# One program without a barrier, gate weights applied per slot, and results added in memory by the scatter

## The chip, the cores and the metric

The kernel runs on one core of one Trainium2 chip. Its time is device microseconds (us) of one execution, and the figure compared is the median over runs. TensorE multiplies, VectorE (DVE), ScalarE (ACT) and GpSimd (POOL) do the elementwise work, and SyncE (SP) issues most transfers; indirect transfers are issued by GpSimd.

## The reference, cut to what matters

The input x has 2 x 1024 tokens of 512 values. Three stages follow one another, each with a residual:

```
x = x + 0.5 * ffn(layernorm(x), gate_w, expert_w, expert_b)     # mixture 1
x = x + mixer(layernorm(x), W_in, conv_w, A_log, dt_bias, ...)  # state-space mixer
x = x + 0.5 * ffn(layernorm(x), gate_w, expert_w, expert_b)     # mixture 2, same weights
# ffn:
logits = einsum('td,ed->te', xf, gate_w)          # 8 experts
top_w, top_i = top_k(logits, 2); top_w = softmax(top_w)
out[t] = sum over its 2 experts e of gate * (xf[t] @ expert_w[e] + expert_b[e])
# mixer:
zxbcdt = (h @ W_in + b_in) * mup;  z, xBC, dt = split(zxbcdt)
xBC = silu(causal_conv4(xBC) + conv_b);  x, B, C = split(xBC)
dt = softplus(dt + dt_bias);  a = exp(-dt * exp(A_log))
states = scan(a, dt * x * B);  y = states . C + D * x
y = groupnorm(y * silu(z)) * norm_w;  return y @ W_out + b_out
```

## The kernel before

The 2048 tokens are 16 tiles of 128 (NT), or four quarters of four tiles (NQ, QT). The residual stream `xres` stays in SBUF for the whole kernel. There is no scheduler: every engine's instructions run in the order in which the program writes them, and semaphores tie the engines together.

**A mixture** (`Mix`, turn 0 and 1). Tokens are normalised on DVE, stored to a DRAM table `xn_rows`, turned on TensorE and multiplied with the gate weights. `choose` and `route` (DVE) pick two experts for each token and sort the 4096 (token, expert) pairs into 39 slot tiles of 128 rows; a slot tile belongs to one expert. `m.table` holds the token of each slot, `m.place` the DRAM row its result goes to, `m.emap_i` the expert of each tile. Then a loop of 39 tiles, with three buffers of each kind (U = 3):

- GpSimd (`expert_pool`) gathers 128 rows of `xn_rows` into `xg` and, five tiles behind, scatters a finished tile `y_sb` to `pair_rows`;
- TensorE turns the tile (L530) and makes 12 products of 512 columns (L541: float32 as high and low parts, three products for each of four slices);
- ScalarE copies the turned tile as the high part (L592), DVE makes the low part (`low`, L753) and adds the bias to the product (`result`, L762).

SyncE, once all scatters have landed, loads `pair_rows` back as two 4 MB halves, first and second choice of every token (`pick_up`, L444), and DVE adds each half, times its gate weight, to `xres` (`combine`, L784: 32 instructions). After mixture 1 DVE also takes the statistics of all 16 tiles there (L913), and the first block of the program ends with a barrier (L943). After mixture 2 `xres` is stored to the output as it is finished (L481).

In mixture 1 the split expert weights are also stored to DRAM, 16 transfers of 1 MB (`keep_experts`, L436), while the slot loop starts; in mixture 2 GpSimd loads them back (`fetch_expert`, L430), four experts ahead of the loop and four (2 to 5) between its first gathers.

**The mixer's opening**, all of it before the steady loop over 8 groups x 4 quarters: DVE normalises (L397), TensorE turns (L416), the high and low parts are made (L1895 on ScalarE, L1972 on DVE), then TensorE makes the time steps (`dt_products`, L1055) and for each quarter four tiles of B and C (`bc_tile`, L1068), which ScalarE takes out of PSUM (`bc_take`), DVE convolves (`convolve_bc`, L1403), ScalarE puts through silu (`bc_silu_part`), and TensorE multiplies (`bc_products`, L1085). In the last quarter stand the softplus of the time steps and the decays (`time_step`, `decays`). Then the weights of the first group are loaded (`load_w`, L1563), split, and the steady loop begins (first product L1105 of tile XA; a mark of every later block is L1132).

## Time and profile before

| | us |
|---|---|
| median of 3 runs (1339.52 to 1341.41) | 1339.58 |
| the profiled execution's own time | 1342.69 |
| its span, first to last instruction | 1340.7 |
| TensorE busy | 1128.1 (84%) |
| DVE busy | 1011.1 (75%) |

Times in rows are us from the start of the span. "Idle before <-X" is how long the engine stood still before a group and who released it. TensorE's busy share is an average over stages: between 230 and 272 and after 1305 it does nothing at all. "SPq" and "POOLq" are instructions that issue transfers.

### The profile page before, as it was taken

What the parts mean: (1) busy time and instruction counts of PE and PEld (TensorE: products, weight loads), DVE (VectorE), ACT (ScalarE), POOL (GpSimd) and SP (SyncE); (2) the same over time, 40 slices, a digit from 0 to 9 for tenths busy, and PEclk for the clock granted to TensorE, in tenths of its full rate; (3) what the DMA queues carried; (4) which work ended last, traced back from release to release, by engine and by line L of the source; (5) the groups of instructions that cost most, each with busy time, mean ns of one, the idle gap of its engine ahead of it and who ended that gap; (6) DMA issues with size and microseconds to landing.
All of it is one profiled execution on the core that took longest, in us unless ns stands there. A gap on an engine that the chain in (4) does not pass through costs nothing.

```text
span 1340.7 us, 26540 instructions
## 1 busy us (share of the span) xinstructions
PE 1128.1 (84%) x7827; PEld 906.5 (68%) x7828; DVE 1011.1 (75%) x1620; ACT 544.9 (41%) x1248; POOL 332.9 (25%) x284
## 2 busy tenths in 40 slices
PE   5758997078768999999999999999999997499980
PEld 5636786056647787778777777777787784378860
DVE  6663333898868999998998999999989997533436
ACT  2501111036844655454645555545555455111110
POOL 1034563071001121212112112111121122256640
PEclk9999999588979999999999999999999998699995
DMA  9559654613466342433333433334324325885439
GB/s 356 212 211 409 218 163 134 227 42 110 159 204 153 84 131 80 114 88 113 104 97 94 120 92 97 104 107 110 88 93 122 85 75 193 312 318 164 164 119 374
DMA packets 111936, 209.15 MB, mean 156 GB/s; under 512 B 13710, under 2 KB 40954, under 8 KB 107542
## 3 DMA queue, kind: packets, MB, share of 16 engines
q1 hardware_dynamic: 96832, 150.86, 36.0%
q0 software_dynamic: 14784, 57.68, 12.3%
q8 instruction: 21, 0.34, 0.1%
q14 instruction: 21, 0.17, 0.0%
q10 hardware_dynamic: 278, 0.10, 0.0%
HBM read 145.67 MB, written 62.91 MB: 156 GB/s over the span
## 4 chain that ended last, share of the span: by engine, by line
PE 39%; DVE 24%; issue 9%; DMA 4%; ACT 2%; DVEq 1%; POOL 1%; SPq 0%; ACTq 0%; POOLq 0%
PE bank L1199 10%; PE bank L1105 10%; PE bank L541 7%; DVE x_c L1403 6%; PE bank L1132 3%; DVE x_c L1486 2%; DVE wts L1425 2%; DVE xres L1477 2%; PE bank L1117 2%; PE bank L1068 2%; DVE xres L784 2%; PE bank L1162 1%; PE bank L530 1%; DVE state L1467 1%; DMA pair_rows<-mix_y_sb,mix_place 1%
## 5 line engine op out<-in xcount | busy, mean ns | idle before, releaser
L1105 PE MATMUL bank<-xn_hi,w_hi 128*128 128x512 f32 x512 | 207.7, 406 | 12.8 <-DVE w_lo L1385 12.8
L1105 PE MATMUL bank<-xn_lo,w_hi 128*128 128x512 f32 x512 | 200.8, 392 | 0.0
L1105 PE MATMUL bank<-xn_hi,w_lo 128*128 128x512 f32 x512 | 200.8, 392 | 0.0
L762 DVE TENSOR_TENSOR mix_y_sb<-bank,mix_eb 128x512 f32<-128x512 f32 x78 | 54.0, 692 | 175.2 <-issue 93.4
L1199 PE MATMUL bank<-wo_hi,y_both 128*128 128x512 f32 x512 | 168.5, 400 | 2.2 <-DVE y_both L1399 1.2
L1425 DVE TENSOR_TENSOR_SCAN wts<-a_flat,ident 128x512 f32<-128x512 f32 x128 | 162.1, 1267 | 3.8 <-DMA a_flat<-a_rows 3.8
L1541 POOL TENSOR_TENSOR rs_grp<-v_grp,minus_half 128x4 f32<-128x4 f32 x32 | 69.3, 2167 | 349.2 <-DVE v_grp L1454 349.2
L592 ACT CAST mix_xg_T_hi<-bank 128x512 fp32r<-128x512 f32 x78 | 45.7, 586 | 261.7 <-PE bank L530 261.7
L1403 DVE SCALAR_TENSOR_TENSOR x_c<-x_raw,par,x_c 128x512 f32<-128x512 f32 x192 | 143.4, 761 | 10.7 <-DVE x_c L1403 0.9
L1535 POOL TENSOR_TENSOR c_ring<-c_ring,e_ring 128x512 f32<-128x512 f32 x32 | 56.8, 1775 | 321.8 <-DVE state L1467 164.1
L1105 PEld LDWEIGHTS bank<-xn_hi,w_hi 128*128 128x128 f32 x512 | 96.8, 189 | 38.1 <-DVE w_lo L1385 13.2
L615 POOL DMA_INDIRECT mix_xg<-xn_rows,mix_table x78 | 78.4, 1005 | 148.4 <-DVE mix_place L737 73.0
L1199 PEld LDWEIGHTS bank<-wo_hi,y_both 128*128 128x128 f32 x512 | 97.5, 190 | 23.4 <-DVE y_both L1399 1.6
L1105 PEld LDWEIGHTS bank<-xn_hi,w_lo 128*128 128x128 f32 x512 | 96.7, 189 | 20.8
L1327 ACT ACTIVATE x_tok<-bank,dt_tok 128x64 f32<-128x64 f32 x512 | 108.3, 365 | 5.0 <-PE bank L1117 3.4
L1105 PEld LDWEIGHTS bank<-xn_lo,w_hi 128*128 128x128 f32 x512 | 97.0, 189 | 18.4
L541 PE MATMUL bank<-mix_w_all,mix_xg_T_hi 128*128 x312 | 103.3, 413 | 3.3 <-DVE mix_y_sb L762 2.1
L1199 PE MATMUL bank<-wo_lo,y_both 128*128 128x512 f32 x256 | 100.6, 393 | 0.0
L1477 DVE SCALAR_TENSOR_TENSOR xres<-bank,rs_grp,xres 128x512 f32<-128x512 f32 x128 | 89.7, 742 | 9.7 <-POOL rs_grp L1541 9.7
L609 POOL DMA_INDIRECT pair_rows<-mix_y_sb,mix_place x78 | 77.2, 989 | 64.1 <-DVE mix_y_sb L762 55.9
L1448 DVE TENSOR_TENSOR wts<-wts,g_in 128x1024 f32<-128x1024 f32 x64 | 78.2, 1222 | 5.5 <-DVE b_dec L1437 4.6
L541 PE MATMUL bank<-mix_w_hi,mix_xg_T_hi 128*128 x156 | 65.5, 420 | 10.7 <-issue 10.7
(267 smaller groups left out, 2177.5 us busy)
## 6 DMA issues: line engine op xcount, KB each, us to landing
a_flat<-a_rows SPq DMA_DIRECT2D x128, 256.0 KB, 3.7
w_raw<-in_L_attn_W_in_dram SPq DMA_DIRECT2D x36, 256.0 KB, 3.8
mix_w_raw<-in_L_ffn_expert_w_dram SPq DMA_DIRECT2D x8, 1024.0 KB, 11.8
xn_rows<-mix_xn SPq DMA_DIRECT2D x8, 1024.0 KB, 9.1
w_parts_hi<-mix_w_hi SPq DMA_DIRECT2D x8, 1024.0 KB
w_parts_lo<-mix_w_lo SPq DMA_DIRECT2D x8, 1024.0 KB
mix_w_raw<-pair_rows SPq DMA_DIRECT2D x8, 1024.0 KB, 12.7
g_rows<-g_stage SPq DMA_DIRECT2D x16, 512.0 KB, 3.0
```

The lines of the kernel that those rows point to most:

```text
L541: last = nc.tensor.matmul(out_banks[u][:], m.xg_T[px][:, u, k, :], m.weights(pw, e, k), start=(k == 0 and n == 0), stop=(k == KD - 1 and n ...
L609: nc.gpsimd.indirect_dma_start(pair_rows[:, :], bass.IndirectOffsetOnAxis(m.place[:, n:n + 1], 0), m.y_sb[:, n % U, :], None).then_inc(m.y ...
L615: nc.gpsimd.indirect_dma_start(m.xg[:, n % U, :], None, xn_rows[:, :], bass.IndirectOffsetOnAxis(m.table[:, n:n + 1], 0)).then_inc(m.xg_in ...
L1105: last = nc.tensor.matmul(banks[i % 2][:], w_grp[pw][:, i, k, :], xn[px][:, k, b.tb * BLK:(b.tb + 1) * BLK], start=(k == 0 and n == 0), st ...
L1199: last = nc.tensor.matmul(out_bank(b, i)[:], y_part[py][:, j, i * P:(i + 1) * P], wo[pw][:, j, :], start=(j == 0 and n == 0), stop=(j == C ...
L1327: last = nc.scalar.activation(x_tok[:, c, h * HD:(h + 1) * HD], half_banks[c // 2][:, first:first + HD], ACT.Copy, scale=dt_tok[:, ds(b.gr ...
L1403: ins = nc.vector.scalar_tensor_tensor(dst, src[:, k:k + BLK], w[k], dst, ALU.mult, ALU.add)
L1425: nc.vector.tensor_tensor_scan(wts[:, c, :], a_rep[:, c, :], ident4[:], 0.0, ALU.mult, ALU.add).then_inc(scan_done, 1)
L1448: nc.vector.tensor_tensor(w, w, g, ALU.mult).then_inc(wts_ready, 1)
L1477: nc.vector.scalar_tensor_tensor(row, out_bank(b, i)[:], rs_grp[:, b.par, i:i + 1], row, ALU.mult, ALU.add).then_inc(out_added, 1)
L1535: nc.gpsimd.tensor_tensor(c_ring[:, b.par, :], c_ring[:, b.par, :], e_ring[:, b.par, :], ALU.mult).then_inc(cdec_made, 1)
L1541: nc.gpsimd.tensor_tensor(rs_grp[:, b.par, :], v_grp[:], minus_half[:, 0:QT], ALU.pow).then_inc(rs_ready, 1)
```

## The change

The two stages of the program become one block, and the way in which a mixture's results come back changes:

- `begin_sum` stores `xres` to a DRAM array (`sum_rows` in mixture 1, the output itself in mixture 2), and the scatter adds its 128 rows to that array in memory (`compute_op=ALU.add`), so `pair_rows`, `pick_up`, `combine` and the final store are gone. Empty slots point out of bounds and are skipped. After mixture 1 each quarter is read back into `xres` (`read_back`).
- Since two experts may add to one token, a tile of a new expert must not be added before the tiles of the earlier ones have landed. ScalarE waits for that (`earlier_experts`; `first_i` holds 16 at a tile that starts an expert).
- The gate weight is applied to the tile: the two weights of each token are appended to its row of `xn_rows` (16 values more, 528 instead of 512, `store_tail`: 2048 pieces of 64 bytes), come in with the gather, DVE picks one (`slot_gate`), and ScalarE multiplies `y_sb` by it (`scale`).
- A gather now waits until the low part of the tile three before is made (`xg_ready`), not until that tile is turned.
- In `route` the gate weights are computed earlier, so DVE waits there for ScalarE's exponential (`gate_exp`).
- The mixer's opening: statistics per quarter (`tile_means`), normalising on ScalarE (`normalise`), all dt products and the softplus before quarter 1, time step and decays inside quarter 1, and the first group's weights XA and XB loaded early.

```diff
+        def begin_sum(sp, m, q):
+            sp.dma_start(m.sums[q * BLK:(q + 1) * BLK, :].rearrange("(t p) d -> p t d", p=P), xres[:, q * QT:(q + 1) * QT, :]
+                         ).then_inc(sums_begun, 16)
...
+            def scale(i, u):
+                act.wait_ge(m.y_ready, m.at(SLOT_STEPS, U + i * U + u + 1))
+                nc.scalar.activation(m.y_sb[:, u, :], m.y_sb[:, u, :], ACT.Copy, scale=m.slot_gate[:, u:u + 1]).then_inc(m.y_scaled, 1)
+
+            def earlier_experts(i, u):
+                later = None
+                for d in range(1, U):
+                    v, turns = (u - d) % U, i + (u - d) // U
...
+                    if later is None:
+                        later = act.value_load(m.first_i[0:1, ds(i * U + u, 1)], min_val=0, max_val=16)
+                    act.wait_ge(m.y_out[v], later + (turns * 16 + m.y_out_before))
...
         def expert_pool(pool, m):
             def scatter(n):
-                pool.wait_ge(m.y_ready, m.at(SLOT_STEPS, U + n + 1))
-                nc.gpsimd.indirect_dma_start(pair_rows[:, :], bass.IndirectOffsetOnAxis(m.place[:, n:n + 1], 0), m.y_sb[:, n % U, :], None
-                                             ).then_inc(m.y_out[n % U], 16)
+                pool.wait_ge(m.y_scaled, m.at(MAX_SLOT_TILES, n + 1))
...
+                nc.gpsimd.indirect_dma_start(m.sums, bass.IndirectOffsetOnAxis(m.place[:, n:n + 1], 0), m.y_sb[:, n % U, :], None,
+                                             compute_op=ALU.add, bounds_check=TOKENS - 1, oob_is_err=False).then_inc(m.y_out[n % U], 16)
 
             pool.wait_ge(m.table_ready, m.at(2, 1))
+            pool.wait_ge(tail_stored, 16 if m is mixes[0] else 32)
             for n in range(MAX_SLOT_TILES):
-                pool.wait_ge(m.turned, m.at(SLOT_STEPS, n + 1))
+                pool.wait_ge(m.xg_ready, m.at(SLOT_STEPS, n + 1))
...
+            dve.wait_ge(m.gate_exp, m.at(2, 1))
+            st.did(nc.vector.tensor_scalar(m.gate_e[:, 2, :], m.gate_e[:, 1, :], 1.0, None, ALU.add))
...
+                nc.vector.scalar_tensor_tensor(m.slot_gate[:, u:u + 1], m.xg[:, u, D + 1:D + 2], m.not_second[:, ds(i * U + u, 1)],
+                                               m.xg[:, u, D:D + 1], ALU.add, ALU.min)
...
-        block1.__exit__(None, None, None)
...
+            def normalise(q):
+                act.wait_ge(mid.rstd_ready, q + 1)
+                for t in range(q * QT, (q + 1) * QT):
+                    if t >= 2 * QT:
+                        act.wait_ge(mid.turned, t - 2 * QT + 1)
+                    nc.scalar.activation(mid.slots[t % (2 * QT)], xres[:, t, :], ACT.Identity, bias=var_eps[:, t:t + 1], scale=rstd[:, t:t + 1]
+                                         ).then_inc(mid.xn_ready, 1)
```

On ScalarE one tile of the slot loop was a copy alone (L592 the high part, then the registers of the next wait):

```order
L588 ISA
L591 REGISTER_ALU
L592 CAST mix_xg_T_hi<-bank 128x512
L590 REGISTER_ALU
L591 REGISTER_ALU
L592 CAST mix_xg_T_hi<-bank 128x512
```

In the changed kernel the same tile is this (L605 the high part of tile n + 2, L621 the flag of a new expert into a register, L609 the scaling of tile n):

```order
L603 ISA
L604 REGISTER_ALU
L605 CAST mix_xg_T_hi<-bank 128x512
L621 ISA
L621 TENSOR_LOAD mix_first_i
L621 ISA x2
L622 ISA
L622 REGISTER_ALU
L608 REGISTER_ALU
L609 ACTIVATE mix_y_sb<-mix_y_sb,mix_slot_gate 128x512
```

So the high part of a later tile now stands behind whatever `scale` of an earlier one waits for. On SyncE, between mixture 1 and the mixer, there stood the last weight store, eight loads of 1 MB of `pair_rows`, the barrier, and the mixer's first loads:

```order
L436 DMA w_parts_lo<-mix_w_lo 128x2048
L444 DMA mix_w_raw<-pair_rows 128x4x512 x8
L943 UNCONDITIONAL_BRANCH
L1816 UNCONDITIONAL_BRANCH
L1818 DMA b_dec<-in_L_attn_W_in_dram 128x4x32
L1823 DMA w_raw<-in_L_attn_W_in_dram 128x4x128 x2
L1825 DMA x_tok<-in_L_attn_b_out_dram 128x512
```

Now one quarter is read back first, then the weights, then three quarters, with no barrier, and XA and XB (L1580) follow the small parameters:

```order
L439 DMA w_parts_lo<-mix_w_lo 128x2048
L450 DMA xres<-sum_rows 128x4x512
L1838 DMA b_dec<-in_L_attn_W_in_dram 128x4x32
L1842 DMA w_raw<-in_L_attn_W_in_dram 128x4x128 x2
L450 DMA xres<-sum_rows 128x4x512 x3
L1848 DMA x_tok<-in_L_attn_b_out_dram 128x512
L1842 DMA w_raw<-in_L_attn_W_in_dram 128x4x128 x2
```

On DVE the decays (L2024 to L2030) stood in the last quarter, directly ahead of its last convolution and of the splits of the first group's weights (L1385):

```order
L2025 SCALAR_TENSOR_TENSOR e_ring<-c_ring,e_ring 128x512
L2026 TENSOR_TENSOR e_ring<-e_ring 128x512
L2027 MEMSET e_ring 128x512
L2028 COPY e_ring<-e_ring 128x4
L2029 MEMSET e_ring 128x4
L2030 SCALAR_TENSOR_TENSOR c_ring<-e_ring 128x512
L1403 SCALAR_TENSOR_TENSOR bc_odd<-a_flat,parb,bc_odd 128x512 x3
L1385 TENSOR_TENSOR w_lo<-w_raw,w_hi 128x512 x4
```

Now they stand in quarter 1, and the convolutions (L1420) of two more quarters follow them:

```order
L2070 MEMSET e_ring 128x512
L2071 COPY e_ring<-e_ring 128x4
L2072 MEMSET e_ring 128x4
L2073 SCALAR_TENSOR_TENSOR c_ring<-e_ring 128x512
L1420 SCALAR_TENSOR_TENSOR bc_odd<-a_flat,parb,bc_odd 128x512 x3
L1420 SCALAR_TENSOR_TENSOR wts<-a_flat,parb,wts 128x512 x3
L1290 COPY g_stage<-bank 128x512 x2
L1420 SCALAR_TENSOR_TENSOR wts<-a_flat,parb,wts 128x512 x6
```

The convolution of quarter 1 that comes right behind the decays is the one whose silu ScalarE must finish before it takes the first tile of quarter 2.

## Rows read from the trace of the kernel before

**Rows 1.** The chain that ended last, near its end: start us, us, what.

```profile
1302.78 2.72 DMA pair_rows<-mix_y_sb,mix_place
1305.99 7.66 DMA mix_y_pick<-pair_rows
```

**Rows 2.** Timeline, 225 to 300: start us, us, engine line, idle before.

```profile
227.82 0.97 POOL L609 DMA_INDIRECT pair_rows<-mix_y_sb,mix_place  x1 [1.50 <-DVE mix_y_sb L762]
230.63 12.56 SPq L444 DMA_DIRECT2D mix_w_raw<-pair_rows  x8
238.61 5.51 DVE L784 SCALAR_TENSOR_TENSOR xres<-mix_w_raw,mix_gates,xres 128x512 f32<-128x512 f32 x8 [11.06 <-DMA mix_w_raw<-pair_rows]
244.16 2.47 DVE L913 BATCH_NORM_STATS2 tile_stats<-xres 128x6 f32<-128x512 f32 x4
272.40 4.02 POOL L2089 TENSOR_TENSOR rstd<-var_eps,minus_half 128x4 f32<-128x4 f32 x4 [43.61 <-POOLq L943]
274.16 3.67 PE L416 MATMUL bank<-ident,z_c 128*128 128x128 f32 x16 [48.07 <-DVE z_c L397]
```

**Rows 3.** Groups of ScalarE; transfers (last column: us from issue to landing).

```profile
L1701 ACT ACTIVATE mix_xn<-xres,var_eps,rstd 128x512 f32<-128x512 f32 x12 | 9.9, 832 | 10.2 <-POOL var_eps L1792 10.2
...
mix_xg<-xn_rows,mix_table POOLq DMA_INDIRECT x78, 3.4
...
b_dec<-in_L_attn_W_in_dram SPq DMA_DIRECT2D x1, 64.0 KB, 2.0
```

**Rows 4.** Timeline of the opening: waits of TensorE, and what stands before the second.

```profile
309.78 2.09 PE L1085 MATMUL bank<-wts 32*128 32x128 f32 x32 [4.01 <-DVE xn_lo L1972]
363.72 3.27 ACT L1927 ACTIVATE e_ring<-e_ring 128x512 f32<-128x512 f32 x5
371.35 2.30 DVE L1403 SCALAR_TENSOR_TENSOR bc_odd<-a_flat,parb,bc_odd 128x512 f32<-128x512 f32 x3
374.30 0.80 PE L1105 MATMUL bank<-xn_hi,w_hi 128*128 128x512 f32 x1 [12.80 <-DVE w_lo L1385]
```

**Rows 5.** Timeline of mixture 1's routing on DVE and ScalarE.

```profile
58.87 0.29 DVE L695 TENSOR_TENSOR mix_rank<-bank,mix_bounds 128x128 f32<-128x128 f32 x1
61.68 0.21 ACT L587 ACTIVATE mix_gate_e<-mix_gate_e 128x16 f32<-128x16 f32 x1
73.77 11.10 DVE L597 TENSOR_TENSOR mix_w_lo<-mix_w_raw,mix_w_hi 128x2048 fp32r<-128x2048 f32 x5 [0.15 <-DVE parb L903]
```

**Rows 6.** Timeline, one tile of mixture 2's loop.

```profile
1240.22 0.59 ACT L592 CAST mix_xg_T_hi<-bank 128x512 fp32r<-128x512 f32 x1 [2.60 <-PE bank L530]
1240.39 0.97 POOL L615 DMA_INDIRECT mix_xg<-xn_rows,mix_table  x1 [0.73 <-PE bank L530]
1240.54 0.69 DVE L762 TENSOR_TENSOR mix_y_sb<-bank,mix_eb 128x512 f32<-128x512 f32 x1 [1.55 <-PE bank L541]
1241.15 0.68 DVE L753 TENSOR_TENSOR mix_xg_T_lo<-bank,mix_xg_T_hi 128x512 fp32r<-128x512 f32 x1
1241.66 0.99 POOL L609 DMA_INDIRECT pair_rows<-mix_y_sb,mix_place  x1 [0.30 <-issue]
```

**Rows 7.** Busy us of PE, PEld, DVE, ACT, POOL (x); TensorE clock; DMA share; GB/s.

```profile
100.00:145.00 45.00, 36.36 (x170) 28.24 (x169) 13.43 (x21) 6.44 (x11) 20.54 (x21) 1.00 0.98 392
145.00:205.00 60.00, 60.00 (x301) 49.47 (x300) 23.95 (x39) 10.87 (x19) 36.37 (x38) 1.00 0.50 162
...
1152.00:1156.00 4.00, 1.04 (x8) 0.80 (x8) 3.96 (x6) 0.00 (x0) 0.00 (x0) 0.50 1.05 434
1156.00:1160.00 4.00, 3.24 (x25) 2.40 (x24) 3.86 (x9) 0.00 (x0) 0.00 (x0) 0.50 0.23 98
```

**Rows 8.** The scatter (L609): who waited for it (us, times), and its landing.

```profile
  DVE mix_y_sb L762: 35.3, 11
...
DMA to landing us min/median/max: 2.7/3.0/11.7
```

**Rows 9.** Timeline of mixture 2's start.

```profile
1150.00 0.18 DVE L703 CAST mix_slot_i<-mix_slot_f 128x32 uint32<-128x32 f32 x1
1161.14 1.07 POOL L615 DMA_INDIRECT mix_xg<-xn_rows,mix_table  x1 [27.20 <-DVE mix_place L737]
```

358 lines of the change are left out of this document (199 added, 159 removed).

## The prediction

> **What bounds the kernel now.** I read the page first: TensorE is busy 84% of the span, so a change can win only where it stands still, or where the loop's pace is set by something else. Then the chain that ended last, from its end. The last scatter is issued at 1302.78 and lands 2.72 later, at 1305.5; then come the loads of the pair rows and DVE's combining [rows 1], until the span ends at 1340.7. That is 35.2 us of tail in which TensorE does nothing. Next the timeline around the end of mixture 1. The last scatter starts at 227.82, its landing releases SyncE at 230.6, DVE gets its first data at 238.61, combines a quarter in 5.51 and takes its statistics in 2.47, four times over; GpSimd's power follows the barrier at 272.40, and TensorE turns the first tile of the mixer at 274.16, after 48.07 idle [rows 2]. From landing to turning it is 43.6 us. In the opening behind that, the two long waits of TensorE are 4.01 before 309.78 and 12.80 before 374.30, the latter with the late decays and a late weight load ahead of it [rows 4]. The steady blocks of the mixer are not touched by the change.
>
> The slot loops have two paces. From 145 to 205 there are 301 recorded products and turns, 16 for each tile: 18.8 tiles in 60 us, 3.19 us each, TensorE full and the DMA engines half busy. From 100 to 145 there are 170, or 10.6 tiles, 4.24 us each, with the DMA engines at 0.98: SyncE's 16 MB of weight stores share them [rows 7]. So 45 - 10.6 x 3.19 = 11 us are lost there, and the wait that ends last is that of DVE for a landed scatter (35.3 us in 11 times; a landing takes 3.0 in the median and 11.7 at most) [rows 8].
>
> **The change part by part.** The sum is made against the profiled execution's span of 1340.7. Its own time is 1342.69, 3.1 above the median of the runs, so every result is carried to the median by subtracting the same gain from 1339.58.
>
> *The tail* goes: -35.2. In its place the last tile is scaled, handed over and added. A scaling is one pass of ScalarE over 128x512 from SBUF, at 0.83 in the nearest row [rows 3], with 0.2 of handing over. How long an adding scatter takes to land is shown nowhere. Below, it can't be quicker than the plain one, 3.0 [rows 8]; above, I take twice the slot rate plus one more trip, about 8, and use 4.5, since a row of 2 KB must be read once more. That makes +2.5 for the tail.
>
> *From mixture 1 to the mixer.* One MB is read back first. Two MB took 8.0 from release to use [rows 2], and the second of them about 1.05 MB / 392 GB/s = 2.7 [rows 7], so one takes 5.4. Statistics of a quarter 2.47 and small ones 0.7; power 1.0 (4.02 for four) and a short product 0.3; first normalising 0.83 [rows 3]; hand-overs 0.3. First turning 11.0 after the landing, not 43.6: -32.6. The landing itself comes 2.5 later, as in the tail: +2.5.
>
> *Inside the opening* DVE's 16 normalisings move to ScalarE, and the statistics, formerly ahead of it, come in: for DVE about a draw. The wait of 12.8 shrinks, as XA and XB are in SBUF early, to about 5.5: ScalarE's taking of the last tile, one convolution (2.30) and one split. The wait of 4.0 may go too. But the chain of time step, exponential, five squarings (3.27) and decays [rows 4] now stands in quarter 1, where ScalarE's silu of the last tile stands behind the convolution that stands behind the decays, and quarter 2's first tile is taken only after that silu. TensorE, two PSUM banks ahead at most, waits for it. I put this new wait at 11, the size of what is saved: 0, with -11 (no new wait) and +10 (twice the new wait) as bounds.
>
> *Routing of mixture 1.* The rank is done at 59.16, and what follows used not to need the exponential. Now it does, and ScalarE, busy with the high weights, runs it at 61.68 and is done at 61.89 [rows 5]: a wait of 2.7 on DVE, all of route queued behind it. Early gate arithmetic adds 0.5 and its old place loses 1.0. The five weight splits starting at 73.77 all shift, and the first expert's products wait for them: +2.2.
>
> *The loop at its full pace.* The three buffers come round every 9.6. Today's result starts at 1240.54 and the scatter at 1241.66 [rows 6]. Now: scaling done at about 1242.1; GpSimd's next gather, which waits for the low part ending at 1241.83, runs to 1242.9; the scatter starts at 1243.2. The buffer is wanted again at 1250.1, so up to 6.9 of landing are free. The gather starts 1.5 later and lands in 3.4 [rows 3], with 9.6 to spend. ScalarE's wait at a new expert (7 times a mixture) holds the next high part; with 4.5 of landing it ends about 3 late, and the high part was made two tiles ahead. GpSimd has 0.73 + 0.30 idle in a tile [rows 6]. All this costs 0; the small gate instruction is covered by DVE's 1.55 idle.
>
> *The loop beside the weight stores.* There landings, not TensorE, set the pace: 4.24 a tile is a gather and a scatter, each waiting its turn among SyncE's packets. Adding reads each destination row too. If a scatter's share of 2.1 rises by half, and the scaling is added to the ring of three buffers (1.5 / 3), a tile takes 5.7 or so; over about 10 tiles that is +14. Below: 0, if the adding packet costs no more turns. Above: +30, with the share doubled and two or three new experts each draining the ring. Mixture 2 has the same beside its eight weight loads for 25 us: +5 (0 to 12).
>
> A rule on this: the Trainium skill (Collectives: The Full Stack, Stop 4) describes the DMA engine's adder as "read-read-write with the add free in between". That is three passes where the trace has two; applied at full pace, the scatter's half of a DMA share of 0.50 would grow to 0.37 and the sum to 0.62, still no bound, and beside the stores it asks for the half more that the row-based sum chose.
>
> *Start of mixture 2.* The 128 KB of gate tails are 2048 pieces; they can be issued from about 1150.5, and the first gather stands at 1161.14 [rows 9]. But the DMA engines are full until 1156 [rows 7] and the new store of 1 MB stands ahead in the same queue (2.7). The nearest row with small pieces, 512 of them, lands in 2.0 [rows 3]; four times the pieces, up to 8. From 1159 on, 5 us: landing at 1164, +3 (0 to 6). In mixture 1 the same delay is covered by the weight splits, which run until 84.9 [rows 5].
>
> By the Trainium skill (DMA: Bandwidth & Descriptors, Specifications) writes under 512 B cost a read-modify-write. The upper 6 is where that would show.
>
> **Sum.** -35.2 + 2.5 - 32.6 + 2.5 + 0 + 2.2 + 14 + 5 + 3 = -38.6. Span 1302, that execution 1304, median 1301.
>
> **The rivals.**
> - *Adds as cheap as plain scatters.* The 14 + 5 fall to 3: 1285. For it: at full pace the DMA engines are half idle [rows 7]. Against it: the pace beside the stores is theirs.
> - *The opening gains inside.* The new wait in quarter 1 is covered, because DVE has convolutions waiting: 1290.
> - *GpSimd becomes the pace.* A tile costs it 0.97 + 0.99 + 2 x 0.30 of 3.19 [rows 6]. If making the descriptors of an add takes 1.9 and not 0.99, the tile needs 3.5, and 70 tiles lose 24: 1325.
> - *Slower than before: landings.* Beyond 6.9 each us of landing adds a third to each of the 78 tiles, 26 us. The gain of 38.6 is gone at 6.9 + 1.5 = 8.4. At 10 the kernel takes 1301 + 81 = 1382. For it: landings of 11.7 exist when the engines are shared [rows 8]. Against it: from 145 on nothing shares them, and that needs the plain 3.0 nearly tripled.
> - *The change doesn't do what it says*: the time steps in quarter 1 hold TensorE longer, +10: 1311.
>
> **How the numbers follow.** Chances: forecast 0.45, cheap adds 0.15, opening gains 0.12, GpSimd 0.10, slow landings 0.13, opening loses 0.05. The forecast's own range is 1288 to 1314. For 8 in 10 the range takes in cheap adds, both opening cases and GpSimd's pace: 1280 to 1330. Some 0.2% (2.7 us) is what a measurement of this kernel tells from no change. Faster holds all cases but slow landings, most of that one being slower: 0.85, 0.02, 0.13.
>
> **What would show it.** The span ends within 6 us of the last scatter's start; the adding scatter (L661) lands in 4 to 5 in the median; first turning of the mixer 11 us after the last landing; DVE idle 2.7 in mixture 1's routing; tiles of 3.2 late and 5 to 6 beside the stores; before XA's first product a wait of 5 to 6, and another of about ten in quarter 1 or 2. Wrong it would be if tiles stay above 3.3 at the end of a loop, or if a wait on ScalarE at every new expert shows up as TensorE standing still.

## The result, and the profile after

The changed kernel takes 1365.82 us (median of four runs; 1364.25 to 1366.12) against 1340.49 for the kernel before: ratio 1.0184, 95% interval 1.0166 to 1.0201. It is 25.3 us slower where a gain of 38.6 was forecast. Its profiled execution took 1365.9, with a span of 1364.1, 23.4 over the span before.

Read by stages, both traces tell where it went. Each line below is a time between two marks, from the timelines.

| stage | before | after | difference | forecast |
|---|---|---|---|---|
| start to first expert product | 87.3 | 89.8 | +2.5 | +2.2 |
| to the last scatter's start, mixture 1 | 140.5 | 178.7 | +38.1 | +16.5 |
| to the mixer's first turning | 46.3 | 13.8 | -32.5 | -32.6 |
| to the first product of its blocks | 128.7 | 131.8 | +3.2 | 0 |
| to the last of these products | 703.3 | 705.3 | +2.0 | 0 |
| to mixture 2's first gather | 55.0 | 58.6 | +3.6 | +3 |
| to the last scatter's start, mixture 2 | 141.6 | 177.5 | +35.8 | +7.5 |
| to the end | 37.9 | 8.6 | -29.3 | -35.2 |

The forecast's two terms of +2.5, for scaling and landing of the last tile, are counted in the loops here. Everything outside the two loops came within 6 us of the forecast. The loops came to 74 us where 24 stood.

The new opening, from the timeline of the changed kernel. [rows 2] has the stage before:

```profile
268.45 1.55 POOL L661 DMA_INDIRECT sum_rows<-mix_y_sb,mix_place  x1 [1.18 <-ACT mix_y_sb L609]
271.25 0.37 SPq L450 DMA_DIRECT2D xres<-sum_rows  x1
276.77 2.48 DVE L2015 BATCH_NORM_STATS2 stats<-xres 128x6 f32<-128x512 f32 x4 [9.92 <-DMA xres<-sum_rows]
281.39 2.23 ACT L1929 ACTIVATE z_c<-xres,var_eps,rstd 128x512 f32<-128x512 f32 x3 [13.70 <-POOL var_eps L2149]
282.26 1.12 PE L419 MATMUL bank<-ident,z_c 128*128 128x128 f32 x4 [16.86 <-ACT z_c L1929]
```

From the landing, at which SyncE issues the read (271.25), to the first turning on TensorE are 11.0 us, the forecast's number. The loops are another matter. The first four scatters of mixture 1, from GpSimd's timeline:

```profile
99.97 1.63 POOL L661 DMA_INDIRECT sum_rows<-mix_y_sb,mix_place  x1 [0.30 <-issue]
...
112.26 1.58 POOL L661 DMA_INDIRECT sum_rows<-mix_y_sb,mix_place  x1 [9.36 <-ACT mix_y_sb L609]
...
124.07 1.59 POOL L661 DMA_INDIRECT sum_rows<-mix_y_sb,mix_place  x1 [8.94 <-ACT mix_y_sb L609]
...
135.96 1.59 POOL L661 DMA_INDIRECT sum_rows<-mix_y_sb,mix_place  x1 [9.01 <-ACT mix_y_sb L609]
```

They are 12 us apart; the kernel before had 4.24 there. The next rows tell what ScalarE's scaling (L609) waited for. GpSimd's scatter waits for the scaling in its turn.

```profile
L609 ACT ACTIVATE mix_y_sb<-mix_y_sb,mix_slot_gate x78: 721/723/727, 97.8 to 1354.0; 128x512 f32<-128x512 f32 x78
its engine sat idle before it (us, times) until:
  DMA sum_rows<-mix_y_sb,mix_place: 71.7, 12
  DMA out_dram<-mix_y_sb,mix_place: 60.7, 13
  DVE mix_y_sb L821: 32.6, 38
```

132 us of ScalarE's idle time, in 25 waits, ended with the landing of an earlier scatter. `earlier_experts` asks for ten of them in each mixture. Seven are for new experts, and three stand at tiles 1, 2 and 3: there the code has no value to compare with yet (`turns == 0`) and waits without a condition, though all four tiles belong to expert 0. One new expert, tile 23 of mixture 2 (same columns as before):

```profile
1294.18 1.59 POOL L661 DMA_INDIRECT out_dram<-mix_y_sb,mix_place  x1 [0.30 <-issue]
...
1296.55 0.60 PE L543 MATMUL bank<-ident,mix_xg 128*128 128x128 f32 x4
...
1299.10 0.72 ACT L609 ACTIVATE mix_y_sb<-mix_y_sb,mix_slot_gate 128x512 f32<-128x512 f32 x1 [5.32 <-DMA out_dram<-mix_y_sb,mix_place]
1299.73 0.56 ACT L605 CAST mix_xg_T_hi<-bank 128x512 fp32r<-128x512 f32 x1
1300.50 0.72 ACT L609 ACTIVATE mix_y_sb<-mix_y_sb,mix_slot_gate 128x512 f32<-128x512 f32 x1 [0.20 <-issue]
1300.53 0.22 DVE L810 SCALAR_TENSOR_TENSOR mix_slot_gate<-mix_xg,mix_not_second 128x1 f32<-128x1 f32 x1 [1.90 <-ACT mix_xg_T_hi L605]
1300.67 0.68 DVE L812 TENSOR_TENSOR mix_xg_T_lo<-bank,mix_xg_T_hi 128x512 fp32r<-128x512 f32 x1
...
1300.96 1.59 POOL L661 DMA_INDIRECT out_dram<-mix_y_sb,mix_place  x1 [3.90 <-issue]
...
1302.33 0.87 PE L554 MATMUL bank<-mix_w_all,mix_xg_T_hi 128*128 x2 [1.99 <-DVE mix_xg_T_lo L812]
```

The scatter issued at 1294.18 lands 4.9 later, at 1299.07. Then come the scaling (0.72) and, 1.1 behind it, the next scatter, 6.8 us after the one before instead of 3.2. At the other new experts the scatter starts 0.8 behind the scaling.

What stops TensorE is another branch of the same wait. ScalarE works in order, so while it waits to scale tile 23 it can't make the high part of tile 26, whose turning (L543) was done at 1297.15. That high part (L605) starts at 1299.73, right behind the scaling and 2.6 us after the turning; most others start 0.1 to 0.2 after theirs. DVE's slot gate and low part waited for it (1.90), and TensorE for the low part: it starts again at 1302.33, after 1.99 of standing still. At tiles 10, 14, 18 and 27, new experts too, the high part of three tiles on comes 1.6 to 3.8 late in the same way. Of TensorE's waits above 1 us in mixture 2's loop, one alone (1.39 before 1226.38) was ended by the landing of a gather; the others go back over the low and the high part to ScalarE.

Standing still has a second price. Busy us of PE, PEld, DVE, ACT, POOL (x), TensorE clock, DMA share and GB/s, before this wait and behind it:

```profile
1294.00:1299.00 5.00, 5.00 (x25) 4.13 (x24) 1.97 (x4) 0.00 (x0) 2.58 (x2) 1.00 0.75 157
1303.00:1306.00 3.00, 3.00 (x9) 2.35 (x8) 0.00 (x0) 0.00 (x0) 2.44 (x2) 0.50 0.91 138
```

Behind the wait the granted clock is 0.50, the lower of the two levels (1.2 and not 2.4 GHz), and TensorE gets through 3 recorded instructions in a us where it did 5. This doesn't follow every wait: behind the one of 2.54 before 1283.21 the clock stayed at 1.00. What it comes to is worked out with the four corners below.

The scatter itself, and its landing, counted from the start of the issue (us, min/median/max):

```profile
L661 POOL DMA_INDIRECT sum_rows<-mix_y_sb,mix_place x39: 1552/1587/1628, 100.0 to 268.4; - x39
L661 POOL DMA_INDIRECT out_dram<-mix_y_sb,mix_place x39: 1549/1589/1656, 1194.2 to 1355.5; - x39
...
DMA to landing us min/median/max: 2.7/5.0/10.7
```

It takes 1.59 us of GpSimd instead of 0.99, and lands in 5.0 instead of 3.0.

### The profile page after: what moved, and what is told of

Read it like the earlier page. It is cut to its first block, busy times and chain, and to the rows that moved or that the text cites. A ratio compares the mean times of both kernels' runs of the same rounds, so it can differ in the third digit from the quotient of the medians.

```text
span 1364.1 us, 27200 instructions
## 1 busy us (share of the span) xinstructions
PE 1157.6 (85%) x7827; PEld 923.7 (68%) x7828; DVE 965.8 (71%) x1626; ACT 608.1 (45%) x1344; POOL 373.5 (27%) x287
## 3 DMA queue, kind: packets, MB, share of 16 engines
q1 hardware_dynamic: 96688, 142.73, 32.7%
## 4 chain that ended last, share of the span: by engine, by line
PE 39%; DVE 24%; issue 13%; DMA 12%; ACT 5%; POOL 4%; DVEq 1%; ACTq 0%; POOLq 0%; SPq 0%
PE bank L1216 10%; PE bank L1122 10%; DVE x_c L1420 6%; DMA out_dram<-mix_y_sb,mix_place 5%; DMA sum_rows<-mix_y_sb,mix_place 4%; PE bank L554 4%; PE bank L1149 3%; PE bank L1085 2%; DVE x_c L1503 2%; DVE wts L1442 2%; POOL mix_xg L668 2%; DVE xres L1494 2%; PE bank L1134 2%; PE bank L505 2%; POOL sum_rows L661 1%
## 5 line engine op out<-in xcount | busy, mean ns | idle before, releaser
L1442 DVE TENSOR_TENSOR_SCAN wts<-a_flat,ident 128x512 f32<-128x512 f32 x128 | 156.7, 1225 | 5.5 <-DMA a_flat<-a_rows 5.5
L1558 POOL TENSOR_TENSOR rs_grp<-v_grp,minus_half 128x4 f32<-128x4 f32 x32 | 59.7, 1865 | 347.0 <-DVE v_grp L1471 347.0
L1420 DVE SCALAR_TENSOR_TENSOR x_c<-x_raw,par,x_c 128x512 f32<-128x512 f32 x192 | 142.2, 755 | 10.7 <-DVE x_c L1420 0.9
L554 PE MATMUL bank<-mix_w_all,mix_xg_T_hi 128*128 x312 | 108.8, 432 | 27.1 <-issue 9.7
L609 ACT ACTIVATE mix_y_sb<-mix_y_sb,mix_slot_gate 128x512 f32<-128x512 f32 x78 | 56.4, 723 | 165.7 <-DMA sum_rows<-mix_y_sb,mix_place 71.7
L668 POOL DMA_INDIRECT mix_xg<-xn_rows,mix_table x78 | 79.7, 1022 | 127.3 <-DVEq L805 51.5
L1216 PEld LDWEIGHTS bank<-wo_hi,y_both 128*128 128x128 f32 x512 | 97.7, 191 | 23.4 <-DVE y_both L1416 1.6
L605 ACT CAST mix_xg_T_hi<-bank 128x512 fp32r<-128x512 f32 x78 | 45.1, 578 | 135.6 <-PE bank L543 135.5
L554 PE MATMUL bank<-mix_w_hi,mix_xg_T_hi 128*128 x156 | 69.7, 447 | 34.6 <-issue 17.4
L554 PEld LDWEIGHTS bank<-mix_w_all,mix_xg_T_hi 128*128 128x128 f32 x312 | 61.3, 205 | 43.4 <-issue 31.6
```

Of the source, the lines that this page charges most:

```text
L554: last = nc.tensor.matmul(out_banks[u][:], m.xg_T[px][:, u, k, :], m.weights(pw, e, k), start=(k == 0 and n == 0), stop=(k == KD - 1 and n ...
L609: nc.scalar.activation(m.y_sb[:, u, :], m.y_sb[:, u, :], ACT.Copy, scale=m.slot_gate[:, u:u + 1]).then_inc(m.y_scaled, 1)
L668: nc.gpsimd.indirect_dma_start(m.xg[:, n % U, :], None, xn_rows[:, :], bass.IndirectOffsetOnAxis(m.table[:, n:n + 1], 0)).then_inc(m.xg_in ...
L1216: last = nc.tensor.matmul(out_bank(b, i)[:], y_part[py][:, j, i * P:(i + 1) * P], wo[pw][:, j, :], start=(j == 0 and n == 0), stop=(j == C ...
L1420: ins = nc.vector.scalar_tensor_tensor(dst, src[:, k:k + BLK], w[k], dst, ALU.mult, ALU.add)
L1442: nc.vector.tensor_tensor_scan(wts[:, c, :], a_rep[:, c, :], ident4[:], 0.0, ALU.mult, ALU.add).then_inc(scan_done, 1)
```

## The experiments

To compare loops I use the time from the first to the last scatter's start: 132.8 and 127.3 us in mixtures 1 and 2 before, 168.4 and 161.3 after. A kernel's time is its median; beside it the ratio to the kernel before on the same chip. Some of these kernels leave something out and serve only to price a part: with the plain scatter each output row holds one expert's share alone, and with "other rows" the second experts' shares are missing from mixture 1's sum and mixture 2's output is x alone.

| kernel | time | ratio (95%) | loop 1 | loop 2 |
|---|---|---|---|---|
| before | 1340.5 | | 132.8 | 127.3 |
| changed | 1365.8 | 1.0184 (1.0166 to 1.0201) | 168.4 | 161.3 |
| plain scatter, waits kept | 1318.6 | 0.982 (0.980 to 0.984) | 147.7 | 135.9 |
| adding, other rows, no waits | 1319.1 | 0.983 (0.981 to 0.985) | 146.1 | 135.8 |
| plain, other rows, no waits | 1298.8 | 0.969 (0.967 to 0.970) | 134.2 | 127.6 |
| first tiles not waiting | 1352.6 | 1.009 (1.007 to 1.011) | 162.8 | 151.3 |
| and scaled ahead of the wait | 1340.5 | 1.000 (0.999 to 1.002) | 158.1 | 146.2 |
| and stores spread | 1341.7 | 1.002 (1.000 to 1.003) | 160.1 | 147.8 |

### Four corners: adding or not, waiting or not

```diff
-                                             compute_op=ALU.add, bounds_check=TOKENS - 1, oob_is_err=False)
+                                             bounds_check=TOKENS - 1, oob_is_err=False)
```

> The changed kernel with a plain scatter in place of the adding one; every wait stays. Each output row then holds one expert's share alone and not the sum of x and two. The changed kernel's loops take 74 us more than before (38 in mixture 1, 36 in mixture 2). Theory A (the waits for landings of earlier scatters make the loss; three in a row at the start of each mixture and seven at new experts): the waits stay, each about 2 us shorter because a plain scatter lands in 3.0 and not 5.0, and GpSimd catches up at 0.6 a tile: 1325 to 1345. Theory B (the adding instruction itself: 1.59 us of GpSimd instead of 0.99, and slower landing): the loops are as before, 1290 to 1300. If the 1.59 comes from the bounds check and not from the add, the scatter still takes 1.59 here and the time stays within 10 us of 1366.

The next kernel adds to other rows, which nobody combines, so that no scatter meets another's and nothing has to wait:

```diff
-        sum_rows = nc.dram_tensor("sum_rows", [TOKENS, D], F32)
+        sum_rows = nc.dram_tensor("sum_rows", [2 * TOKENS + MAX_SLOT_TILES * P, D], F32)
...
-                    earlier_experts(i, u)
...
-                nc.gpsimd.indirect_dma_start(m.sums, ...
-                                             compute_op=ALU.add, bounds_check=TOKENS - 1, oob_is_err=False)
+                nc.gpsimd.indirect_dma_start(sum_rows[:, :], ...
+                                             compute_op=ALU.add)
```

> Adding scatters with no wait between experts, made possible by other rows: a token's two experts add to two different rows of a larger array, spare slots to spare rows, with no bounds check. The second expert's share is left out of the sum of mixture 1, and mixture 2's output is x alone. Theory A (waits make the loss): the loops take what they took before, 1290 to 1300. Theory B (the add itself): at most the bounds check is saved, 1345 to 1366. The scatter's time on GpSimd shows which of the two, add or bounds check, makes 1.59 of 0.99: with 0.99 here it was the bounds check.

The same without the add:

```diff
-                                             compute_op=ALU.add)
+                nc.gpsimd.indirect_dma_start(sum_rows[:, :], ..., m.y_sb[:, n % U, :], None)
```

> Neither adding nor waiting: the kernel with disjoint rows, and its scatter plain. Mixture 1's second shares are left out of the sum and mixture 2's output is x alone, as there. It gives the fourth corner: adding with waits 1365.8, plain with waits 1318.6, adding without waits 1319.1. If the two costs only matter together, it is near both, 1312 to 1318. If each has a price of its own, it is what the loops of before give: 1294 to 1302.

Scatter and landing of the adding kernel without waits, then of the plain one with neither:

```profile
L659 POOL DMA_INDIRECT sum_rows<-mix_y_sb,mix_place x78: 1550/1590/1652, 99.6 to 1308.8; - x78
...
DMA to landing us min/median/max: 4.5/5.2/14.6
```

```profile
L659 POOL DMA_INDIRECT sum_rows<-mix_y_sb,mix_place x78: 969/991/1036, 100.4 to 1288.0; - x78
...
DMA to landing us min/median/max: 2.7/3.0/10.6
```

The 1.59 is the add's: it stays without the bounds check (the second kernel has none) and it goes with the check kept (1.01 in the first). Each of my two theories was half right. Against 1298.8 adding alone costs 20.3 and waiting alone 19.8, which would make 40; together they cost 67.0. The remaining 27 us belong to neither alone. The last corner also prices everything else in the change: without adds and waits it gains 42 us on the kernel before (its final combination is left out, as in the changed kernel the tail is).

TensorE's own rows split these prices. They reach from the first product of a loop to its last, first for the kernel with neither, then for the changed one (columns as above, two loops each):

```profile
90.40:232.10 141.70, 130.64 (x616) 104.04 (x616) 53.86 (x114) 49.21 (x75) 70.75 (x73) 1.00 0.68 251
1151.30:1285.50 134.20, 131.03 (x616) 105.95 (x616) 53.79 (x113) 49.13 (x75) 74.89 (x80) 0.97 0.60 203
```

```profile
89.80:265.40 175.60, 141.26 (x616) 110.57 (x616) 54.77 (x114) 47.13 (x75) 93.14 (x72) 0.92 0.77 195
1185.10:1352.40 167.30, 139.82 (x616) 110.97 (x616) 54.62 (x113) 46.97 (x75) 97.36 (x79) 0.92 0.71 155
```

| both loops, us | length | TensorE busy | standing still |
|---|---|---|---|
| neither | 275.9 | 261.7 | 14.2 |
| waiting alone | 296.4 | 269.7 | 26.7 |
| adding alone | 295.0 | 271.4 | 23.6 |
| both | 342.9 | 281.1 | 61.8 |

The same 616 instructions in a loop keep TensorE busy 19.4 us longer in the changed kernel, at a mean granted clock of 0.92 instead of 1.00 and 0.97. So of the 67.0 some 19 are the same work done more slowly, and 48 are standing still. The part that belongs to neither change alone is nearly all standing still (26 of 27).

### Taking waits away, and shortening them

```diff
                     if isinstance(turns, int) and turns == 0:
-                        act.wait_ge(m.y_out[v], m.y_out_before + 16)
+                        if (i, u) == (1, 1):
+                            act.wait_ge(m.y_out[v], m.y_out_before + 16)
                         continue
```

> The changed kernel without the three unconditional waits of its first tiles (tiles 1, 2 and 3 of each mixture wait for the landing of every scatter before them, though expert 0 owns them all). Theory A: these three cost 24 us in mixture 1 (tile results 12 us apart beside the weight stores, against 4.2 before) and 14 in mixture 2, so 1325 to 1340. Theory C (beside the weight stores the adds are paced by the DMA engines anyway): mixture 1 gains under 8 and only mixture 2 the rest, 1345 to 1355. Theory B: no change, 1360 to 1366.

It gave 13.2: loop 2 lost 10.0 (theory A had 14) and loop 1 only 5.6 (theory A had 24), as theory C had it: beside the weight stores the landings are slow (up to 14.6), wherever one waits for them. This kernel, and those below that keep its condition, need an expert 0 that fills its first four tiles, as it does here.

```diff
-                    earlier_experts(i, u)
-                    scale(i, u)
+                    scale(i, u)
+                    earlier_experts(i, u)
+                    act.sem_inc(y_go, 1)
```

> The kernel without the three unconditional waits (1352.6), and ScalarE scales a tile before it waits for the earlier experts' landings and not after; GpSimd waits for both. The chain at a new expert was landing, 0.72 of scaling, 0.74 to the scatter. If the chain landing, scaling, scatter is what a new expert costs, 0.7 to 1.5 us come off each of 14: 1335 to 1343. If the tiles behind it are late anyway because GpSimd (3.18 us of work in a tile of 3.2) cannot catch up on anything, the saving is the same, as each us saved is kept. If ScalarE's blocked queue (the high parts behind the wait) is the cost, nothing changes: 1350 to 1355.

It takes 12.1 less, the loops 4.7 and 5.1. Seven waits times the 0.72 of a scaling are 5.0: the us taken out of the chain is gained in full at every new expert. Nothing in this loop makes up for a wait: TensorE has 3.19 us of work in a tile of 3.19, and GpSimd 3.18. The expectation held that a blocked ScalarE would show no gain, but that doesn't follow: the next high part, too, now starts 0.72 earlier behind the landing. So this run doesn't tell the path over the scatter from the path over the high part; the trace above does. A kernel in which the wait stands on another engine than ScalarE was not run.

In addition, the stores of the expert weights are spread over the tiles:

```diff
+KEEP_AT = [1, 5, 9, 13, 17, 21, 25, 29]
...
+                sp.wait_ge(m.product_done, m.at(SLOT_STEPS, U + KEEP_AT[e]))
```

> The same, and the sixteen stores of the split weights (16.8 MB) go out one expert at a time, behind the products of tiles 1, 5, 9, ... 29 of mixture 1, and not all ahead of the first tiles. If the slow landings of the first tiles (10 to 15 us) are the stores' doing, mixture 1 gains about 10 and the time is 8 to 12 below the kernel without the spread. Rival: at the adding kernel's DMA share of 0.72 the stores then slow every tile, and it is the same or up to 10 slower.

The rival's time held: no gain (1341.7 against 1340.5). Loop 1 takes 160.1 with the 16.8 MB spread out and 158.1 with them in front.

### What makes the 27: GpSimd's queue, the ring, or the landing

Work that nobody needs, a filler, is put on GpSimd ahead of each scatter of the kernel with plain scatters and waits. Theory P says that GpSimd's full queue makes the 27, theory L that the longer landing does. First a memset:

```diff
+                pool.wait_ge(filled, m.at(MAX_SLOT_TILES, n))
+                nc.gpsimd.memset(m.gate_tail[:], 0.0).then_inc(filled, 1)
                 nc.gpsimd.indirect_dma_start(m.sums, ...
```

> The plain scatter with every wait (1318.6), and ahead of each scatter GpSimd fills a small tile, to give its queue about the 0.6 us that the adding scatter takes longer to issue. Each output row holds one expert's share alone. Theory P (GpSimd's pace: with 3.18 us of work in a tile of 3.2 no wait is ever caught up): 1345 to 1366. Theory L (the landing, 5.0 and not 3.0): 1318 to 1325. Half and half if both count: about 1340.

Then two:

```diff
+                for k in range(2):
+                    pool.wait_ge(filled, m.at(2 * MAX_SLOT_TILES, 2 * n + k))
+                    nc.gpsimd.memset(m.gate_tail[:], 0.0).then_inc(filled, 1)
```

> The first filler took 0.33 us, and with it 0.17 in place of a gap of 0.30, so it added only 0.2 a tile and left GpSimd 0.4 of slack. Here two fillers, one waiting for the other, stand ahead of each plain scatter, for about 3.2 us of GpSimd work in a tile, as the adding scatter makes. Each output row holds one expert's share alone. Theory P (GpSimd's pace): 1335 to 1355, well over 1318.9. Theory L (the landing alone): 1318 to 1326.

Then one multiplication, of 12 of the 16 token tiles, and at last of all:

```diff
+                nc.gpsimd.tensor_tensor(m.gate_tail[:, 0:12, :], m.gate_tail[:, 0:12, :], m.gate_tail[:, 0:12, :], ALU.mult).then_inc(filled, 1)
```

> The two fillers made 3.47 us of GpSimd work in a tile, more than TensorE's 3.19, so about 22 of their 27 us is that excess over 78 tiles. Here one small multiplication of 128x192, put at 0.7 us, brings it to the 3.18 of the adding scatter. Each output row holds one expert's share alone. Theory P (no slack, so no wait is caught up): 1330 to 1345. Theory L (the landing, 5.0 and not 3.0): 1318 to 1326.

```diff
-                nc.gpsimd.tensor_tensor(m.gate_tail[:, 0:12, :], m.gate_tail[:, 0:12, :], m.gate_tail[:, 0:12, :], ALU.mult).then_inc(filled, 1)
+                nc.gpsimd.tensor_tensor(m.gate_tail[:], m.gate_tail[:], m.gate_tail[:], ALU.mult).then_inc(filled, 1)
```

> The filler multiplied once more, 128x256: GpSimd's work in a tile goes from 2.98 to about 3.12 us, the adding scatter's 3.18 all but reached, with the scatter plain and every wait kept. Each output row holds one expert's share alone. With 2.98 it was 1320.8, with no filler 1318.6, with 3.47 1345.8. If only work beyond TensorE's 3.19 a tile costs anything: 1320 to 1324. If the lack of slack is what keeps a wait from being caught up: 1328 to 1345.

| GpSimd's work in a tile, scatter plain, waits kept | time | loop 1 | loop 2 |
|---|---|---|---|
| 2.6 (no filler) | 1318.6 | 147.7 | 135.9 |
| 2.8 | 1318.9 | 146.4 | 135.6 |
| 3.0 | 1320.8 | 149.2 | 135.9 |
| 3.1 | 1323.4 | 148.7 | 139.1 |
| 3.5 | 1345.8 | 159.8 | 147.8 |

The first filler was too small to tell anything, and the pair of them too large, as my expectation for them did not allow for. GpSimd's timeline with the third:

```profile
1251.31 1.03 POOL L664 DMA_INDIRECT out_dram<-mix_y_sb,mix_place  x1 [0.17 <-issue]
1252.65 0.97 POOL L671 DMA_INDIRECT mix_xg<-xn_rows,mix_table  x1 [0.30 <-issue]
1253.64 0.52 POOL L663 TENSOR_TENSOR mix_gate_tail<-mix_gate_tail 128x192 f32<-128x192 f32 x1
1254.33 1.03 POOL L664 DMA_INDIRECT out_dram<-mix_y_sb,mix_place  x1 [0.17 <-issue]
```

Filled up to 3.1, the queue costs at most 4.8 of the 47 us that lie between the adding and the plain scatter, waits kept. The adding kernel's 3.18 was not met exactly; but the pair of fillers leaves no slack at all, and of its 27.2 the work beyond 3.19 is 0.28 x 78 = 22. So with a plain scatter's landing a full queue by itself is not what costs (theory P). Nor does the landing alone give the sum. It is 2.2 longer (5.0 against 2.8 in these kernels), which in 20 waits would be 44, and 20.3 of the 47 are there without any wait, so that 27 are left for them: not every wait is paid in full.

What the traces show is this. With the third filler a new expert's scatter comes 4.3 us behind the one before (landing 2.8, scaling 0.72, 0.8 to the scatter), and the held high part is made in time: TensorE has no wait of 0.5 us or more in mixture 2 behind 1206. With the adding scatter it comes 6.3 to 7.1 behind at most new experts, the high part comes too late, and TensorE stands still. A plain scatter with a longer landing, or an adding one with a free queue, was not run, so how the 27 divide between the long landing and the full queue stays open.

The next kernel has six buffers instead of three for mixture 2's results, in `xres`, which is idle then. It is compared with its twin of three buffers (1337.4 us, below), in which mixture 1 neither adds nor waits:

```diff
+RING = 2 * U
...
+                    self.y_sb = xres[:, 0:RING, :]
...
-                for d in range(1, U):
-                    v, turns = (u - d) % U, i + (u - d) // U
+                for d in range(1, RING):
+                    k = h * U + u - d
+                    v, turns = k % RING, j + k // RING
```

> The mixed kernel with DVE's adds (1337.4), and mixture 2 has six result buffers in place of three (in x's place in SBUF, which is free once the sums have begun), each with its own landing semaphore; a new expert then waits for five earlier scatters, and the first tiles no more than they must. If adding costs 8 us a mixture because a buffer is back too late (result, scaling, issue and a landing of 5.2 against three tiles' 9.6), those 8 come back, and part of the seven waits' 10 is covered by tiles in store: 1322 to 1332. If the loss is GpSimd's 3.18 us a tile with no slack, a deeper ring only moves the wait and it stays within 3 of 1337.

It takes 1341.3 (ratio 1.000, the twin's is 0.9986), and loop 2 149.8 against 147.9 with three buffers: a deeper ring gives nothing, so a late buffer is not what costs. ScalarE still holds the next high part while it waits, and TensorE stood still behind it in six waits of 1.2 to 2.9 us in mixture 2. GpSimd waited 27.6 us in 12 waits for ScalarE's word. Why adding costs 8 to 12 a mixture with no wait at all is not settled; the queue's 3.18 and the DMA share (below) both speak for it.

### The opening without adding scatters

Both mixtures scatter the scaled rows plainly into pair rows; mixture 1's are added into `xres` by GpSimd's direct DMAs, a quarter at a time:

```diff
+        def add_back(pool, j, q):
+            if j:
+                pool.wait_ge(x_added[q], added_before(q) + 16)
+            nc.gpsimd.dma_start(xres[:, q * QT:(q + 1) * QT, :], pair_part(j, q), accum_op=ALU.add).then_inc(x_added[q], 16)
```

> The new opening without adding scatters: rows are scaled on ScalarE as in the changed kernel, scattered plainly to two rows per token as before, without waits between experts; mixture 1's two halves are added to x in SBUF by GpSimd's direct DMAs with an add, quarter by quarter, and mixture 2 ends with the old read-back and DVE adds. If the opening is worth what its stages show (32.5 gained from landing to first turning, 5.2 lost inside, 2.5 lost in routing, 3.6 at mixture 2's start) and the second quarter's read costs 5 more, the time is about 1324, range 1316 to 1332. Rival: a DMA that adds into SBUF runs at half the rate, so that quarters come 5 us apart and later ones hold the opening: 1335 to 1345.

It takes 1355.8: the rival, and worse. The direct DMAs that add into SBUF, eight of 1 MB (the landing is told for six of them):

```profile
L463 POOL DMA_DIRECT2D xres<-pair_rows x8: 1286/1368/1898, 238.1 to 275.3; - x8
...
DMA to landing us min/median/max: 9.9/12.0/18.4
```

Loop 2 was 127.3 as before, so scaling, the later gather and the gate tail cost the loop nothing; loop 1 was 134.0.

Then mixture 1 alone goes this way, with its first halves read by SyncE and added by DVE, and mixture 2 has adding scatters:

```diff
+        def read_back(sp, q):
+            if q == 2:
+                sp.wait_ge(mid.var_ready, 1)
+            sp.dma_start(y_back[q], pair_part(0, q)).then_inc(x_in[q], 16)
+
+        def add_back(q):
+            nc.gpsimd.dma_start(xres[:, q * QT:(q + 1) * QT, :], pair_part(1, q), accum_op=ALU.add).then_inc(x_added[q], 16)
```

> The best of both, if the parts add up: mixture 1 scatters scaled rows plainly to two rows per token, with no waits; the new opening runs by quarters on the first halves read by SyncE, the second halves added to x in SBUF by GpSimd's direct DMAs, and one DVE add per tile; mixture 2 adds into the output with the scaling ahead of the wait. Sum against before's span: +2.5 routing, +3.9 loop of mixture 1, -26 from landing to first turning, +6 inside the opening, +2 mixer, +3.6 mixture 2's start, +19 its loop, -29.3 its tail, so -18: 1322, range 1314 to 1332. Rival: the adding direct DMAs (12 us for two quarters) hold quarters 1 to 3 again as in the kernel that read both halves so, and the opening inside loses 16 and not 6: 1332.

It takes 1357.6, ratio 1.013, where 1322 was expected. Four such DMAs in flight took 13.6 to 30.7 to land, and something was unforeseen: the mixer's blocks took 723.7 and not 703.3. The longest waits of DVE between 440 and 1120 (us in total, times, longest), first of this kernel, then of the padded one below:

```profile
DVE wts L1472 <- issue: 17.7, 6, 3.6
DVE state L1514 <- PE bank L1209: 11.0, 8, 1.6
DVE xres L1524 <- issue: 8.0, 6, 1.7
```

```profile
DVE state L1527 <- PE bank L1222: 12.4, 8, 1.6
DVE x_c L1546 <- PE bank L1222: 11.0, 7, 1.6
```

The next kernel does without the DMAs that add, and DVE adds both halves:

```diff
-                for i in range(QT):
-                    st.did(nc.vector.tensor_tensor(xres[:, q * QT + i, :], y_back[q][:, i, :], xres[:, q * QT + i, :], ALU.add))
+                for j in range(2):
+                    for i in range(QT):
+                        st.did(nc.vector.tensor_tensor(xres[:, q * QT + i, :], y_back[q][j][:, i, :], xres[:, q * QT + i, :], ALU.add))
```

> The mixed kernel with no DMA that adds into SBUF: both halves of a quarter are read by SyncE (1 MB each) into buffers that are free by then, and DVE adds them, 8 operations of 0.69 a quarter. In the mixed kernel the four adding DMAs took 37 us for 4 MB and the second turning waited. First landing to first turning 20 instead of 22, inside the opening 6 less waiting for quarters but 16 more DVE work: 1345 to 1355 if the mixer's blocks cost what they cost there (723.7 us from the first to the last, 703.3 before); 1326 to 1335 if they go back to 705.

It takes 1337.4, ratio 0.9986 (0.9975 to 0.9998), next to no gain; the blocks were back at 702.4. First turning came 24.3 earlier, but the opening behind it took 145.6 and not 128.7, as DVE's 32 adds only moved into it.

Then mixture 1 as before the change (no scaling on the way), with the gates applied in the opening's adds:

```diff
-                        st.did(nc.vector.tensor_tensor(xres[:, q * QT + i, :], y_back[q][j][:, i, :], xres[:, q * QT + i, :], ALU.add))
+                        t = q * QT + i
+                        st.did(nc.vector.scalar_tensor_tensor(xres[:, t, :], y_back[q][j][:, i, :], gates1[:, j, t:t + 1], xres[:, t, :], ALU.mult, ALU.add))
```

> The mixed kernel with DVE's adds, but mixture 1 is that of the kernel before (no scaling, no gate columns, gates applied by DVE where the halves are added, the gather sent once its buffer has been turned), and mixture 2's first tiles wait only where a new expert begins. Mixture 1's last scatter stood at 227.8 before and at 235.2 in the mixed kernel, so 7.4 come back: 1330, range 1326 to 1334. Rival: the opening is bound by DVE, which has nothing less to do, and the blocks of the mixer again wait for instructions as in the first mixed kernel (723.7 and not 703): 1350.

It takes 1355.3, ratio 1.011. Its loop 1 was 133.0, as forecast, but the blocks took 725.1: twice in each round of the group loop DVE waited for nothing that the profile shows, 18.0 us in 6 waits at one place and 8.3 in 6 at another. Twelve clearings ahead of the opening:

```diff
+            for n in range(12):
+                st.then(nc.vector.memset(no_steps[:], 0.0))
             tile_means(0)
```

> The last kernel with twelve more small clearings of the same tile on DVE ahead of the opening, while DVE waits for the read-back anyway: they only move the mixer's group loop in DVE's program, from the 477th to the 489th instruction that the program's order counts (before: 486th, the mixed kernel with DVE's adds: 489th; both show no wait for instructions; the 473rd and 477th show two such waits in each group). If the place in the program is what costs, the mixer's blocks take 703 and not 725, and the time is 1333 (1330 to 1337). If DVE is held by something else that this kernel does, it stays at 1355.

It takes 1331.8, ratio 0.9945 (0.9932 to 0.9959): 0.5% faster than the kernel before. The blocks took 701.0, and the waits are gone. The twelve clearings are the only difference from the last kernel.

## Why the prediction was wrong

**Right, by trace.** Tail gone; landing to turning -32.5 (forecast -32.6); route +2.5 (+2.2): DVE waited 2.85 for the exponential where 2.7 was forecast; opening inside +3.2 (0, between -11 and +10), with a wait of 4.7 where 5.5 stood, and one of ScalarE's chain of 10.8 in three parts where 11 stood; mixture 2's start +3.6 (+3).

**Slightly off.** The tail gave 29.3 and not 32.7: the last scatter lands in 2.7, but the span goes on for 5.9 behind that.

**Right in size: adding.** The terms of 14 and 5 for an adding scatter beside the stores and loads come to 19. With adding and no waits the loops are 11.9 and 8.2 longer than with neither, 20 in all. The landing was put at 4.5 and measured 5.0.

**Wrong: "All this costs 0"**, the loop at its full pace. This is the step that failed: the waits between adding scatters were put at nothing, and beside the adds they cost 46.7 us (1365.8 against 1319.1). I compared landings only with the time until a buffer is wanted again (6.9 us free), and said of ScalarE's wait at a new expert that "it ends about 3 late, and the high part was made two tiles ahead". The prediction named the right place and drew the wrong conclusion. The two high parts in store were used up: the wait for tile 23 held ScalarE for 5.32 us, the high part of tile 26 was made 2.6 us after its turning, and TensorE stood still for 1.99. From one scatter to the next at a new expert it is landing 5.0, scaling 0.72 and 0.8 to the issue, 6.5 against 3.19 a tile, and neither TensorE (3.19) nor GpSimd (3.18) can win anything back. Mixture 2, whose start alone lies beside loads, measured +35.8 from its first gather to its last scatter; +7.5 was forecast. Of the prediction's two signs of being wrong the second appeared: TensorE stood still 0.7 to 2.9 us at each of mixture 2's last six new experts. The first did not: scatters between the waits mostly came 3.19 apart.

**Missed: the clock.** No term of the sum had it. Behind several of the waits TensorE ran at 0.50, and in the two loops it was busy 281.1 us, where the kernel with neither adds nor waits has 261.7.

**Missed: the first tiles.** The wait without a condition at tiles 1 to 3 was in the diff; I counted seven waits a mixture where there are ten. Taking them away gave 5.6 in loop 1, where tiles had been 12 us apart beside the stores, and 10.0 in loop 2.

**The rivals.** *Slow landings* was the one on the right side, by the wrong way: it decided at 8.4 us of landing, through the ring; the landing was 5.0, and cost through waits. *GpSimd's pace*: I saw the issue doubling as a possibility (1.9); it is 1.59, which by that sum costs nothing, and by the fillers at most 5 with a plain scatter's landing. (The rival's own sum has a slip: 70 tiles of 3.5 lose 22, not 24.)

**The adder.** In the stretch from 1200 to 1250 the DMA share of the plain and of the adding kernel, both without waits, with the same gathers beside:

```profile
1200.00:1250.00 50.00, 50.00 (x246) 40.67 (x245) 21.32 (x46) 19.75 (x31) 30.12 (x31) 1.00 0.50 162
```

```profile
1200.00:1250.00 50.00, 49.13 (x238) 39.41 (x237) 21.16 (x45) 19.53 (x30) 38.48 (x30) 1.00 0.85 152
```

If a scatter's share was half of 0.50, it went from 0.25 to 0.60 at fewer bytes (152 GB/s, not 162). The Trainium skill (Collectives: The Full Stack, Stop 4) calls the add free between read, read and write; from its three passes I had worked out an estimate of 0.62 in all, so the trace does not agree, and the measurement decides.

## What to carry to other kernels

Before a plain write followed by one bulk pass is turned into a read-modify-write with ordering waits, count the waits, those of the first rounds too, and charge each with landing plus all that stands between landing and the next issue. Then ask what else stands in the queue of the engine that waits: here it was the high part that TensorE needed next, and where TensorE has no slack, nothing wins the time back. Read the granted clock behind each wait, as a wait can be paid a second time there. Price both halves apart and together: here each costs 20 us, both 67. And where one engine's code is moved or lengthened, look for waits on nothing in a loop far from the change before explaining a slower stage.
